# A two-layer decoder on eight cores: 55 matmuls whose result nobody reads are left out

### What is the reference?

```python
x = _layernorm(x + _L1_attn_ref(x, L1_attn_W, L1_attn_b), axis=-1)
x = _layernorm(x + _L1_xattn_ref(x, ctx_1024, ctx_1024, ...), axis=-1)
x = _layernorm(x + _L1_ffn_ref(x, L1_ffn_w_router, L1_ffn_w1, L1_ffn_w3, L1_ffn_w2, ...), axis=-1)

def _L1_attn_ref(x, W, b):
    qkv = jnp.einsum('bsd,fd->bsf', x, W) + b
    q, k, v = jnp.split(qkv, 3, axis=-1)
    attn = jnp.einsum('bik,bjk->bij', q, k) / k.shape[-1]
    attn = jax.nn.softmax(attn, axis=1)
    out = jnp.einsum('bij,bjk->bik', attn, v)
    return out

# _L1_xattn_ref: 16 heads of 16, rotary embedding, each query sees the keys in a window of 65
# positions up to its own; only 64 keys exist, so few queries see any
# _L1_ffn_ref: 8 experts of 512 hidden units, silu(h1) * h3, top 2, plus one shared expert
```

### What was edited?

The helper and its six calls are deleted; nothing else is changed.

```diff
-                def keep_warm(n, spare=bank[3]):
-
-                    for _ in range(n):
-                        mm(spare[:, :], identb[:], causalb[:].unsqueeze(1).to_broadcast([P, 4, P]), start=True, stop=True)
...
                     last.then_inc(s["d_s"], 1)
-                keep_warm(3, bank[5])
...
                 last.then_inc(s["d_out"], 1)
-                keep_warm(16)
...
                 last.then_inc(s["w_q"], 1)
-                keep_warm(6)
...
                 last.then_inc(s["w_s"], 1)
-                keep_warm(12)
...
                 last.then_inc(s["w_pv"], 1)
-                keep_warm(4)
...
                 last.then_inc(s["w_out"], 1)
-                keep_warm(14)
```

### What does the profiler show before the change?

One profiled execution on the slowest core, in us unless ns is written; L12 is line 12 of the kernel. 1 busy time (PEld: TensorE's weight loads), 2 busy tenths in 40 slices (PEclk: granted clock), 3 DMA queues, 4 the chain that ended last, 5 costly groups with the idle time before them and its releaser, 6 DMA issues.

```text
span 397.4 us, 6371 instructions; the slowest of 8 cores (377.9 to 397.4 us)
## 1 busy us (share of the span) xinstructions
PE 335.0 (84%) x1701; PEld 229.6 (58%) x1701; DVE 225.8 (57%) x544; ACT 141.8 (36%) x334; POOL 72.2 (18%) x69
## 2 busy tenths in 40 slices
PE   2991436999999995699899998898788988999991
PEld 1780213422323334377768876775437878999991
DVE  1172759820200034758467676344424989999994
ACT  1340000144445340133254622122003655666650
POOL 0100200000000000200322200001402535565520
PEclk9886566688888886778578889999969999999997
DMA  7769993625211412000000001500401545665300
GB/s 174 214 138 104 184 201 42 181 43 225 40 13 16 74 18 41 0 0 3 0 0 2 0 0 34 153 0 3 119 0 32 168 129 152 172 183 167 106 30 26
DMA packets 38602, 31.68 MB, mean 80 GB/s; under 512 B 15700, under 2 KB 32924, under 8 KB 38172
## 3 DMA queue, kind: packets, MB, share of 16 engines
q1 hardware_dynamic: 38568, 31.28, 34.4%
HBM read 27.81 MB, written 3.46 MB: 79 GB/s over the span
## 4 chain that ended last, share of the span: by engine, by line
PE 63%; DVE 12%; issue 9%; DMA 7%; SPq 4%; ACT 3%; DVEq 1%; POOL 1%; POOLq 0%; ACTq 0%
PE bank L502 12%; PE bank L385 9%; PE bank L594 4%; PE bank L716 4%; PE bank L486 4%; PE bank L718 3%; PE bank L717 3%; PE bank L390 3%; SPq L311 3%; DMA p_scr<-r_parts 3%; DMA r_k<-p_scr 2%; PE bank L468 2%; PE bank L554 2%; DMA W<-in_weights 2%; PE bank L650 2%
## 5 line engine op out<-in xcount | busy, mean ns | idle before, releaser
L796 ACT ACTIVATE r_parts<-bank 128x512 f32<-128x512 f32 (+3 forms) x64 | 26.7, 436 | 79.8 <-PE bank L489 79.4
L977 POOL TENSOR_TENSOR w13l<-fbuf,w13h 128x512 fp32r<-128x512 f32 x36 | 47.2, 1314 | 40.8 <-ACT w13h L874 39.4
L502 PE MATMUL bank<-r_parts,r_k 128*48 128x512 f32 (+3 forms) x128 | 53.0, 516 | 0.0
L716 PE MATMUL bank<-XTh,w13h 128*128 128x256 f32 x144 | 40.9, 284 | 1.8 <-DVE XTl L1390 1.8
L468 PE MATMUL bank<-r_q,r_qpos 96*128 96x128 bf16 (+3 forms) x64 | 22.3, 407 | 22.0 <-DVE r_q L1140 15.0
L717 PE MATMUL bank<-XTh,w13l 128*128 128x256 f32 x144 | 40.7, 283 | 0.0
L718 PE MATMUL bank<-XTl,w13h 128*128 128x256 f32 x144 | 40.7, 282 | 0.0
L1163 DVE RECIPROCAL r_k<-r_k 128x256 f32<-128x256 f32 x4 | 7.0, 1749 | 50.6 <-DMA r_k<-o_scr 50.6
L929 POOL TENSOR_SCALAR veps<-mv 128x2 f32<-128x2 f32 x6 | 1.4, 226 | 160.1 <-DVE mv L997 160.1
L1444 DVE TENSOR_TENSOR w2l<-fbuf,w2h 128x256 fp32r<-128x256 f32 x36 | 28.8, 799 | 1.0 <-ACT w2h L880 0.3
L716 PEld LDWEIGHTS bank<-XTh,w13h 128*128 128x128 f32 x144 | 27.6, 192 | 2.0 <-issue 2.0
(11 more groups left out here) (201 smaller groups left out, 685.5 us busy)
## 6 DMA issues: line engine op xcount, KB each, us to landing
fbuf<-in_experts SPq DMA_DIRECT2D x36, 256.0 KB, 3.0
fbuf<-in_experts SPq DMA_DIRECT2D x36, 128.0 KB, 2.7
fbuf<-in_f SPq DMA_DIRECT2D x1, 2304.0 KB
W<-in_weights SPq DMA_DIRECT2D x1, 1544.0 KB, 7.8
p_scr<-r_parts SPq DMA_DIRECT2D x6, 256.0 KB, 7.5
r_q<-p_scr SPq DMA_DIRECT2D x12, 128.0 KB, 6.3
r_k<-p_scr SPq DMA_DIRECT2D x12, 128.0 KB, 7.7
W<-in_weights SPq DMA_DIRECT2D x1, 1280.0 KB, 12.8
```

Source lines behind the costliest of these rows:

```text
L502: mm(m_[2 + head % 2][0:3 * DH, P * jj:S], vpos[h][:, n, :], pt[h][:, n % 4, 0:P * (NJ - jj)], start=(jj == 0), stop=(jj == NJ - 1), skip_ ...
L716: mm(dst, lh, rh, start=start, stop=False, skip_group_check=True)
L796: A(pt[h][:, m % 4, 0:n_q], m_[m % 2][:, 0:n_q], ACT.Exp).then_inc(g["a_ex"], 1)
L977: pool.tensor_tensor(w13l[:, c % N13], raw13[:, c % NR], w13h[:, c % N13].bitcast(F32), ALU.subtract)\
```

### What were the times without the change?

| what | us |
|---|---|
| timed, median of 3 runs (lowest, highest) | 383.84 (382.93, 384.64) |
| span of the profiled execution, slowest core (core 0), clock 0.840 | 397.4 |
| span of the same execution on core 5, clock 0.913 | 377.9 |
| busy on core 0: TensorE | 335.0 (84%) |
| busy on core 0: VectorE | 225.8 (57%) |
| busy on core 0: ScalarE | 141.8 (36%) |
| busy on core 0: GpSimd | 72.2 (18%) |

### What happened to the run time?

New time over old: 1.0152, so slower.

Without the 55 matmuls the kernel takes 389.64 us (387.94 to 390.27) against 384.0 us: 1.0152 times the time of before, with a 95% interval of 1.0117 to 1.0187. It is slower by some 5.6 us.

A forecast was written before the change was run, and what follows sets the result against it. It took a chain of short steps among TensorE, VectorE, ScalarE and GpSimd as the bound where the change acts. 383.8 - 1.6 saved + 6.6 lost by the clock = 388.8 us, taken as 388.2 for possible expert-stage absorption, within 384.8 to 391.2 us.

The forecast's parts named there:

- The clock falls in the gap of the layer norm: Second layer's attention: without fillers TensorE idles 4.6 us during the layer norm, clock at 0.5 from about 276 us.
- Projections 1.0 to 1.9 us longer, scores doubled, transposes and the product with v 0.8 us longer, output projection unchanged: Attention at half clock: 1.98 us projections grow, 1.97 us scores double, transposes and product add 0.8; output projection already half.
- The experts lose 2.4 us at their start: Expert stage begins with 4 to 5 us at half clock: first chunk 1.4 us late, next ones about 1 us more.
- 1.6 us are won directly: Second layer's chain, scores to experts: removing three filler groups standing on it saves 1.6 us together.
- The three fillers ahead of the product with v: Filler group on the chain before the product with v: its removal saves 0.65 us.
- The four: Group of four fillers, 1.55 us: VectorE's reciprocal and product hide the larger part, so about 0.6 us is won.
- The fourteen: Last filler group, 4.46 us, ending at 299.34 against VectorE's normalisation at 298.77 us: 0.3 to 0.5 us won.

### Why was the prediction right, and which of its steps missed?

The main cause of the 5.6 us is TensorE's clock. The 55 matmuls held it at 2.4 GHz through waits on other engines; without them it falls to 1.2 GHz in the 4.7 us gap of the third layer norm and stays there, on five of the eight cores with one short return, until 3 to 9 us into the experts. The run that shows it kept all 55 instructions and cut each to 32 columns: it took 391.0 us, with the slow times of the kernel without them. The prediction said 388.2 us within 384.8 to 391.2 us, and slower; 389.64 us was measured. The numbers of the steps are those of core 0 where no other is named.

- *The clock falls in the gap of the layer norm.* Right. The granted clock went from 1.00 to 0.50 at about 262 us, 4.7 us after TensorE's last matmul.
- *Projections 1.0 to 1.9 us longer, scores doubled, transposes and the product with v 0.8 us longer, output projection unchanged.* Right: 1.98 to 3.66 us, 1.97 to 3.76 us, 1.09 to 1.90 us for the product, and 1.94 to 1.95 us for the output projection. The transposes stayed at 0.64 us, as the clock had come back to 0.93 in their window. The last part holds only for cores 0, 3, 4 and 5: on the other four the output projection ran at full clock before, and on core 1 it grew from 1.06 to 1.95 us.
- *The experts lose 2.4 us at their start.* Right in mechanism and near in size. With the last 14 fillers alone put back their clock was 1.00 and they took 83.65 us on the four cores that were never at 0.81 (84.2 us over all eight); without any 86.1 us. Before, the cores that started them at full clock and kept it took 83.2 to 83.8 us. Two others had their dip of the clock inside the experts (86.6 and 86.7 us), so that part of the loss was there already, and two were at 0.81 for most of them (86.3 us). Without the latter two the mean loss was 1.5 us.
- *1.6 us are won directly.* This step failed, the term was mis-sized: core 0 won 1.3 us, and 0.65 us of that were lost again in a term that the sum left out, so 0.6 us were left. The three fillers ahead of the product with v hid nothing (0.65 us expected, 0.0 found): from the last score to the end of the product 4.32 us passed before and 4.30 us after, because the product then waits 0.61 us for VectorE's scaled v (timeline of TensorE after, core 0):

```profile
254.29 2.83 PE L640 MATMUL bank<-r_q,r_parts 128*128 128x256 f32 x12 [0.61 <-DVE r_q L1306]
```

  The four gave 0.5 us (1.55 to 1.02 us). The fourteen gave 0.8 us (4.45 to 3.69 us from the output projection to the transposes behind the layer norm), but these transposes now run at half clock and take 1.10 instead of 0.45 us, the term that was left out. And a filler could be won back only where it ran at half clock. On cores 1, 2, 6 and 7, which had no dip there, neither the four nor the fourteen cost the chain anything. Chain of waits of core 1 before:

```profile
290.17 0.97 PE bank L638 x4
...
291.19 0.32 PE bank L698 x2
...
292.01 1.06 PE bank L702 x4
...
296.77 0.74 PE bank L711 x4
```

  From the end of the product (290.17 us) to the next transposes pass 1.02 us, and 1.01 us after; from the output projection to the transposes behind the layer norm 3.70 us, and 3.69 us after.
- *A gain that wasn't foreseen.* 1.24 us came back between projections and scores (2.80 to 1.56 us). Before, two short additions of VectorE ran 1.60 us, ending with the third of three subtractions that GpSimd makes there on the experts' weights; with slower projections GpSimd was done first, and they ran 0.37 us; the prediction had no term for it. Moving that subtraction behind the additions in the kernel with all fillers brought them from 1.60 to 0.52 us.

So the two misses nearly cancelled, by luck: 1.6 us expected, 0.6 + 1.24 us found. Between first score and first expert matmul on core 0 the sum is 1.68 + 1.79 + 0.81 + 0.65 + 0.1 of the small waits - 1.3 - 1.24 = 2.5 us; it went from 40.5 to 43.0 us. The prediction read core 0 alone, and that core had its dip of the clock late in this part, as had cores 3, 4 and 5 (40.5 us; they lost 2.5 to 2.8 us). Cores 1, 2, 6 and 7 took 38.6 to 38.8 us and lost 4.4 to 4.9 us.

Where the loss sits: with only the last 14 fillers taken out the kernel was 3.0 us slower, with only those 14 left it was 2.8 us slower. In the traced executions the two parts, as means of the cores that were not held at 0.81, grew by 3.7 and 1.5 us, 5.2 us of the 5.6 us; the other 0.4 us was not found. That the slowest of eight cores sets the time is not the reason: over the timed executions the mean of the eight core spans rose as much, from 379.6 to 385.3 us.

Not settled: with the 3, the 4 and the 14 out the kernel took 389.63 us, as much as with all out. The mean of its core spans rose by 3.1 us only, about as with the 14 alone out (2.7 us), so some 2.3 us of its loss are a slowest core that lies further above the mean (5.4 us, before 3.1 us). Why it does was not found.

### What carries over to other kernels?

A matmul without a use is free where TensorE waits anyway, and pays when the real matmuls on the path behind it would otherwise run at half clock: here they cost the chain nothing on a core that stayed at full clock and 1.3 us on one where 18 of them ran wholly or in part at half clock, and they saved 5.6 us net. Look at the granted clock in the windows behind each gap, and price a filler by the real matmuls that run at half clock without it, here 1.97 against 3.76 us for the same four. The Trainium skill ("TensorE: Matmul & The Clock Gate", "Part 1: The HAM clock gate") puts the penalty of the ramp at under 1% of a typical kernel's span. Here the clock fell more than once ahead of short chained matmuls, and leaving the fillers out cost 1.5%.

### What did the runs show of the hardware that was not expected?

- With all fillers the clock still dipped on most cores, at different places. Cores 0, 3, 4 and 5 had it behind the product with v of the cross-attention and took 40.5 us for the attention part; cores 1 and 2 had none there and took 38.6 us. Core 6 had its longer one as the experts began, which then took 86.7 us instead of 83.7 us. Windows of core 6 before:

```profile
280.00:291.50 11.50, 7.75 (x49) 3.92 (x47) 4.18 (x13) 1.53 (x4) 0.93 (x2) 1.00 0.00 0
291.50:295.00 3.50, 3.50 (x18) 3.50 (x18) 0.37 (x2) 0.72 (x2) 0.00 (x0) 0.52 0.02 5
295.00:299.00 4.00, 4.00 (x22) 4.00 (x22) 0.80 (x3) 0.64 (x3) 1.27 (x1) 0.56 0.29 89
```

- There is a third level. Core 2 before went through most of its experts at 0.81 and took 86.3 us for them:

```profile
320.00:340.00 20.00, 20.00 (x152) 20.00 (x152) 19.70 (x40) 12.68 (x33) 10.45 (x9) 0.81 0.62 175
```

  "TensorE: Matmul & The Clock Gate" of the Trainium skill, "Seeing it yourself", names it: a limiter of peak current takes a whole die to 13/16 of the clock once three of its cores run dense matmuls. The level agrees with the trace, the whole die only in part: in this execution core 3 was at 0.81 as well, but cores 0 and 1 of the same die show 1.00 all through their experts. With only the last 14 fillers kept, all four cores of that die were at 0.81 for 25 to 27 us of the experts.
- An addition of VectorE with both inputs in SBUF waited out GpSimd's whole subtraction: 1.60 us for two against 0.37 us. The second of the two took 1.30 us. The Trainium skill has it as a rule ("SBUF — State Buffer", "Who interferes with whom"): the engine that comes second on the shared port pair is blocked for the other's whole instruction. The trace agrees: the additions ended at 282.56 us, the subtractions at 282.48 us.
